# The order of the filling in a kernel of correlation attention and low-rank experts

### What is the reference?

```python
def _L0_cond_ref(x, A, B, adapter_ids):          # SCALING = 1, rank 16
    Bx = jnp.einsum('bni,bri->bnr', x, B[adapter_ids])
    return jnp.einsum('bnr,bor->bno', Bx, A[adapter_ids])

def _L0_attn_ref(x):                             # L = 1024, top_k = int(log(L)) = 6
    f = jnp.fft.rfft(xh, axis=-1)
    corr = jnp.fft.irfft(f * jnp.conj(f), n=L, axis=-1)
    weights, delay = jax.lax.top_k(corr, top_k)
    tmp_corr = jax.nn.softmax(weights, axis=-1)
    idx = (init_index + delay[..., None]) % L
    pattern = jnp.take_along_axis(xh[:, :, :, None, :], idx, axis=-1)
    return jnp.sum(pattern * tmp_corr[..., None], axis=-2)[:, 0]

def _L0_cond2_ref(x, weights, condition):
    return jnp.einsum('bct,bcd->bdt', x, weights[condition])

def _L0_ffn_ref(x, W_base, b_base, W_router, A_stack, B_stack):   # 8 experts, top 2, rank 16
    ...
    h = jnp.einsum('nd,erd->ner', xf, A_stack) * combine[..., None]
    return xf @ W_base.T + b_base + jnp.einsum('ner,eor->no', h, B_stack) * 2.0

x = x + _L0_attn_ref(_L0_cond_ref(x, A, B, itok_B_4_50))          # x: (64, 64, 1024) float32
x = x + _L0_ffn_ref(_L0_cond2_ref(x, cond2_weights, itok_B_0_15), ...)
```

### What was edited?

The program of three engines is reordered between the first weights and the first slot; the instructions are the same ones. On TensorE tile 0's correlation stands ahead of the second group's A and of tile 1's x; the transposes of w 4 and of tile 2's x ahead of the folds; tile 2's adapter_out ahead of the spectrum of A. On ScalarE eo_high(0) stands ahead of tile 0's y store, tile 1's and tile 2's y copy and store follow the square (tile 2's after exp), and fold_out comes later. On VectorE tile 0's search follows w_low(2), the folds follow the first rolled add, and the rolled adds and low parts are dealt out anew.

```diff
--- before.py
+++ after.py
@@ -773,33 +773,33 @@
             w_transposed(1)
             adapter_out0()
             w_transposed(2)
+            pe.wait_ge(back_l, 1)
+            correlation(0)
             a_transposed(1)
             x_transposed(1, 0)
             x_transposed(1, 1)
             b_times_x(1, 1, 0)
             bx_repeated(1)
-            pe.wait_ge(back_l, 1)
-            correlation(0)
 
             w_transposed(3)
             spectrum(1, 1, 0)
             adapter_out(1, 1)
+            w_transposed(4)
+            x_transposed(2, 0)
+            x_transposed(2, 1)
             pe.wait_ge(at_out, 4)
             fold_transposed(1)
-            w_transposed(4)
+            b_times_x(2, 2, 0)
+            bx_repeated(2)
             pe.wait_ge(ft_out, 2)
             bs_transposed()
-            x_transposed(2, 0)
-            x_transposed(2, 1)
-            b_times_x(2, 2, 0)
-            bx_repeated(2)
             correlation(1)
 
             w_transposed(5)
             spectrum(2, 2, 0)
+            adapter_out(2, 2)
             pe.wait_ge(bs_l, 1)
             a_spectrum(1, False)
-            adapter_out(2, 2)
             a_spectrum(1, True)
             w_transposed(6)
             w_transposed(7)
@@ -997,39 +997,39 @@
             w_high(1)
             act.wait_ge(back_l, 1)
             y_copy(0)
+            eo_high(0)
             y_store(0, 0)
             a_beside(1)
             w_high(2)
-            eo_high(0)
             x_out(1, -LAG)
             a_out(1)
             stack_high(1)
+            exp(0)
             side_by_side(b_side, b_st).then_inc(bst_side, 1)
 
             w_high(3)
             square(1)
-            exp(0)
-            fold_out(1)
-            w_high(4)
             y_copy(1)
             y_store(1, 1)
+            w_high(4)
+            x_out(2, -LAG)
             eo_high(1)
-            x_out(2, -LAG)
+            fold_out(1)
+            stack_high(2)
             act.wait_ge(st_ps, 2)
-            stack_high(2)
             copy(bs_hi[:, :].rearrange("q (p j) -> q j p", j=KC),
                  x_ps[:, :].rearrange("q (j p) -> q j p", j=KC)).then_inc(bs_h, 1)
 
             w_high(5)
             square(2)
             exp(1)
+            y_copy(2)
+            y_store(2, 2)
             a_high(1, 2, 0)
             spectrum_high(1)
             w_high(6)
+            eo_high(2)
             w_high(7)
-            y_copy(2)
-            y_store(2, 2)
-            eo_high(2)
             mixed_out(0)
             slots(slot, FILL)
 
@@ -1222,41 +1222,40 @@
             low(back_lo[:, :, :].rearrange("p a c -> p (a c)"), back_st[:, :],
                 back_hi[:, 0:4, :].rearrange("p a c -> p (a c)")).then_inc(back_l, 1)
             w_low(1)
+            eo_low(0)
             w_low(2)
-            eo_low(0)
+            dve.wait_ge(ident_in, 16)
+            top_delays(0, 0)
             bx_masked(1)
             stack_low(1)
-            folds_1(dve, 1)
-            folds_2(dve, 1)
-            folds_3(dve, 1)
-
-            dve.wait_ge(ident_in, 16)
-            top_delays(0, 0)
             weights(0)
             add_y(0)
             w_low(3)
             add_rolled(0, 0)
+            folds_1(dve, 1)
+            folds_2(dve, 1)
+            folds_3(dve, 1)
             w_low(4)
+            add_rolled(0, 1)
             eo_low(1)
             bx_masked(2)
-            add_rolled(0, 1)
+            add_rolled(0, 2)
             stack_low(2)
 
             top_delays(1, 1)
+            add_rolled(0, 3)
+            w_low(5)
             dve.wait_ge(bs_h, 1)
             low(bs_lo[:, :].rearrange("q (p j) -> q j p", j=KC), x_ps[:, :].rearrange("q (j p) -> q j p", j=KC),
                 bs_hi[:, :].rearrange("q (p j) -> q j p", j=KC)).then_inc(bs_l, 1)
-            add_rolled(0, 2)
-            w_low(5)
-            add_rolled(0, 3)
             add_rolled(0, 4)
-            spectrum_low(1)
-            w_low(6)
             weights(1)
             add_y(1)
-            w_low(7)
+            w_low(6)
+            spectrum_low(1)
             add_rolled(1, 0)
             eo_low(2)
+            w_low(7)
             mixed_low(0)
             add_rolled(1, 1)
             add_rolled(1, 2)
```

### What did one profiled run look like?

One profiled execution on the slowest core, in us unless ns is written; L12 is line 12 of the kernel. 1 busy time (PEld: TensorE's weight loads), 2 busy tenths in 40 slices (PEclk: granted clock), 3 DMA queues, 4 the chain that ended last, 5 costly groups with the idle time before them and its releaser, 6 DMA issues.

```text
span 811.9 us, 14450 instructions
## 1 busy us (share of the span) xinstructions
PE 767.7 (95%) x4828; PEld 655.3 (81%) x4828; DVE 614.1 (76%) x1397; ACT 367.6 (45%) x655; POOL 433.4 (53%) x446
## 2 busy tenths in 40 slices
PE   2975599999999999999999999999999999999997
PEld 1865588888888888888888888888888888888886
DVE  2246896887888788887888788887888788888842
ACT  3455435445554445445554445444554444444311
POOL 0014475575577644675577655674477655555410
PEclk9766899999999999999999999999999999999999
DMA  7749777887888988888887988887978978886621
GB/s 194 240 144 248 259 245 231 269 249 232 270 262 243 271 251 247 270 245 245 268 263 248 265 270 247 256 245 224 287 251 248 269 246 264 253 257 206 207 79 52
DMA packets 65662, 193.20 MB, mean 238 GB/s; under 512 B 13549, under 2 KB 23181, under 8 KB 62613
## 3 DMA queue, kind: packets, MB, share of 16 engines
q0 software_dynamic: 23040, 83.90, 35.3%
q1 hardware_dynamic: 31988, 72.93, 31.0%
q10 hardware_dynamic: 10560, 35.47, 11.2%
HBM read 117.55 MB, written 50.33 MB: 207 GB/s over the span
## 4 chain that ended last, share of the span: by engine, by line
PE 82%; DVE 6%; DMA 5%; ACT 2%; issue 2%; SPq 1%; POOL 1%; ACTq 0%; POOLq 0%; DVEq 0%
PE o_ps L522 45%; PE h_ps L661 7%; PE x_ps L650 6%; PE c_ps L522 5%; DMA rolled<-y_d,off 4%; PE t_ps L596 3%; PE t_ps L619 3%; PE x_ps L547 3%; PE x_ps L529 2%; PE t_ps L606 2%; PE t_ps L626 2%; DVE row L1099 2%; PE t_ps L522 1%; DVE eo_lo L1040 1%; PE t_ps L612 1%
## 5 line engine op out<-in xcount | busy, mean ns | idle before, releaser
L1296 POOL DMA_INDIRECT rolled<-y_d,off x160 | 166.1, 1038 | 288.4 <-DVE row L1099 163.2
L1099 DVE SCALAR_TENSOR_TENSOR row<-rolled,weight,row 128x1024 f32<-128x1024 f32 x160 | 224.9, 1405 | 15.4 <-DMA rolled<-y_d,off 9.2
L522 PE MATMUL o_ps<-wt_hi,x_hi 128*128 128x512 f32 x512 | 216.4, 423 | 0.6 <-ACT o_ps L915 0.6
L522 PE MATMUL o_ps<-wt_lo,x_hi 128*128 128x512 f32 x512 | 202.6, 396 | 0.0
L522 PE MATMUL o_ps<-wt_hi,x_lo 128*128 128x512 f32 x512 | 201.9, 394 | 0.0
L522 PEld LDWEIGHTS o_ps<-wt_hi,x_hi 128*128 128x128 f32 x512 | 96.4, 188 | 25.9 <-issue 5.7
L522 PEld LDWEIGHTS o_ps<-wt_hi,x_lo 128*128 128x128 f32 x512 | 96.2, 188 | 23.1
L522 PEld LDWEIGHTS o_ps<-wt_lo,x_hi 128*128 128x128 f32 x512 | 96.7, 189 | 15.7
L1319 POOL TENSOR_TENSOR turn<-turn 128x256 f32<-128x256 f32 x64 | 97.2, 1538 | 2.6
L661 PE MATMUL h_ps<-aw,turn 128*128 128x136 f32 x512 | 65.6, 282 | 0.0
L650 PEld LDWEIGHTS x_ps<-mix,row 128*128 128x128 f32 x512 | 62.0, 192 | 2.7
(11 more groups left out here) (167 smaller groups left out, 1409.8 us busy)
## 6 DMA issues: line engine op xcount, KB each, us to landing
y_d<-y ACTq DMA_DIRECT2D x64, 512.0 KB, 3.6
row<-in_x SPq DMA_DIRECT2D x32, 512.0 KB, 7.6
out<-row SPq DMA_DIRECT2D x32, 512.0 KB
adapter<-g_hi SPq DMA_DIRECT2D x62, 256.0 KB
adapter<-g_lo SPq DMA_DIRECT2D x31, 256.0 KB
r<-in_L_cond_A SPq DMA_DIRECT2D x60, 64.0 KB, 3.7
r<-in_L_cond_B SPq DMA_DIRECT2D x56, 64.0 KB, 5.4
rolled<-y_d,off POOLq DMA_INDIRECT x160
```

The costliest lines, as they stand in the source:

```text
L522: last = pe.matmul(dst, a, b, start=start and n == 0, stop=stop and n == len(todo) - 1, skip_group_check=seeded_dst)
L1099: dve.scalar_tensor_tensor(rows[:, :], from_buffer[:, :], weight[:, n:n + 1], rows[:, :], ALU.mult, ALU.add).then_inc(sum_step, 1)
L1296: pool.indirect_dma_start(out=rolled[at % RB][:, :], out_offset=None, in_=y2_d[u], in_offset=bass.IndirectOffsetOnAxis(ap=off[s % 2][:, n: ...
```

### What were the times without the change?

| what | value |
|---|---|
| time, median of three runs | 810.97 us (808.81 to 812.83) |
| the profiled execution | 813.78 us, its span 811.9 us |
| PE busy (matmul) | 767.7 us, 95% of the span |
| DVE busy | 614.1 us, 76% |
| POOL busy | 433.4 us, 53% |
| ACT busy | 367.6 us, 45% |
| PE busy in 40 to 50, 60 to 70, 90 to 100 us | 7.34, 4.41 and 4.03 us of 10 |
| PE busy in 150 to 200 us | 50.00 us of 50 |
| granted TensorE clock in 40 to 50, 70 to 80, 110 to 120 us | 0.50, 0.66 and 1.00 |

### What happened to the run time?

New time over old: 0.9928, so faster.

The changed kernel takes 805.61 us (median of 18 runs) where the kernel before takes 811.43 us in the same comparison: a ratio of 0.9928, 95% interval 0.9906 to 0.9949, so 0.7% faster. One of the 18 runs was a slow one of 2620.28 us, which the ratio leaves out. The profiled execution after took 804.64 us, with a span of 802.8 us.

What follows compares the result with a forecast made beforehand. TensorE was taken as the bound once the slots run, so only an earlier tile 2 correlation pays: eo_lo 4.1 us sooner, 810.97 - 4 = 807.0 us, range 802.5 to 811.5.

Steps and rivals of the forecast that it cites:

- the gain is made in the filling and stays: Before the first slot: TensorE bounds the slots, so time gained ahead of them should stay to the end almost whole.
- the first half: Tiles 0 and 1 in the filling: tile 0's search near 49.5 instead of 57.84 us, tile 1's some 4 us sooner.
- the last step: End of the filling: with tile 2's y stored early, its eo_lo ends near 94.8 us, 4.1 us sooner.
- part of it is lost again: Adapter spectrum: bs_lo behind a rolled add and w 5's low parts, so only 1.4 us sooner; g_hi stays near 88.59.
- 4 us forecast: Whole kernel: the 4.1 us gained at tile 2's eo_lo was to stay, 810.97 - 4 = 807 us.
- The feared case: ScalarE, held at tile 2's y, delays g_hi some 5 us, tile 2 follows later: 813 us; chance of slower 0.09.

Runs made afterwards that it cites:

- The middle part: Undone alone in the changed kernel (folds, their transposes on TensorE and tile 1's y copy back in their old places): ratio to the kernel before 0.9979.

### Why was the prediction right, and where a step missed?

The forecast was 807.0 us (802.5 to 811.5), faster by over 0.5% with a chance of one half; the measured median is 805.61 us for 811.43. Time, side and size came out, yet not all by the way that was forecast. Moments in this part are counted from the start of ScalarE's copy of tile 0's y, which stands ahead of everything that was moved (42.58 us in the trace before, 39.15 us in that of the changed kernel). Up to the repeat of tile 3's Bx two traces of the changed kernel differ by up to 1.6 us in them.

**The main cause.** Tile 0's search no longer stands behind tile 1's x and the folds, so VectorE gets sooner to all that follows in its program, and tile 1's search starts 5.4 us sooner, at 29.5 for 34.9 us. Every later milestone that counts moves with it: tile 2's search by 5.2 us, the moment at which TensorE repeats tile 3's Bx in the first slot by 5.4 us, the kernel by 5.8 us. It takes two parts of the change together. With tile 0's correlation and search put back behind tile 1's x the ratio to the kernel before was 0.9992; with the folds put back ahead of tile 0's weights, and tile 1's y copy behind w 4, it was 0.9979; with both left as in the change and only the last part put back (tile 2's y copy behind w 7, and bs_lo, the low parts of the expert stack, straight behind tile 1's search) it was 0.9942, for 0.9928 of the whole. The early search lets VectorE form tile 0's sum early; with the folds still between search and sum, the sum started 11.1 us behind the search for 5.8. From the sum to tile 1's search the changed kernel's chain is VectorE's own program, with the folds in it: 17.6 us, for 14.8 us before.

**Right: the gain is made in the filling and stays.** The forecast read TensorE as full in the slots. It has 0.6 us of idle time before the o_ps matmuls, the base matmul, before and after, and the two slots behind the third projection took 46.60 us before (195.43 - 148.83) and 46.60 after (187.49 - 140.89). From there to the end of the span it was 663.1 us before (811.9 - 148.83) and 661.9 and 666.4 us in two traces of the changed kernel (802.8 - 140.89, 805.3 - 138.87), so the slots as a whole show no change beyond their scatter.

**Right in kind, too small, and by another way: the first half.** Tile 0's search was forecast near 49.5 us, 6.9 us behind the y copy at 42.58 us, and came 6.1 behind it. Tile 1's search was to gain 4 us and gained 5.4. The way from the one to the other was to be tile 1's y, for which the early sum frees the buffer. The trace shows another: tile 1's y copy, done 16.5 us behind tile 0's, had waited for its own product on TensorE and is not on the chain to tile 1's search, which runs through VectorE until tile 1's eo_lo and tile 2's masked Bx (24.1 and 25.0 us). The adapter spectrum, TensorE's transform of the next group's A, was to start 1.4 us sooner and started 2.8 us sooner (76.80 - 39.15 for 83.00 - 42.58). The high part of it that ScalarE makes, g_hi, forecast to stay, came 1.5 us sooner (83.64 - 39.15 for 88.59 - 42.58).

**Wrong: the last step.** The forecast let part of the early gain be lost ("part of it is lost again"), had tile 2's early y win it back, and took the end of the filling, tile 2's correlation, for the moment that counts. A part was lost: the spectrum started at 37.7 us, and at 34.8 us with the last part of the change put back. But most of the gain does not come from tile 2's early y: with that last part put back the kernel kept 0.9942. Tile 2's correlation did start 5.8 us sooner (89.66 - 39.15 for 98.92 - 42.58), and 5.3 us of it are there without the early y (90.84 - 39.82). Nor does the end of that correlation count in full. The first projection, right behind it, came 7.2 us sooner and the kernel 5.8 us. In the first slot TensorE's repeat of tile 3's Bx needs a masked Bx from VectorE, which comes there only behind tile 2's search, and that search starts at 55.3 us with the last part and 55.2 us without, the repeat at 61.4 and 61.6 us. TensorE came 1.9 us sooner to its first projection, 1.4 us of it by a higher clock, and waited 2.7 us instead of 0.7.

**Luck in the size.** That 4 us forecast came near 5.8 us measured owes something to luck: the first half gained more than was forecast and carried through to the end, where the forecast had part of it lost and won back by tile 2's early y.

**The feared case.** The forecast's case against itself was that ScalarE would be held in front of tile 2's y copy and would delay g_hi by some 5 us. ScalarE did sit still there until tile 1's sum was done, 6.8 us, and yet g_hi came sooner: the wait was over at 79.67 us, before TensorE had the spectrum ready (76.80 + 6.52 = 83.32 us).

**What stays open.** A share of 0.1% for the last part is within the scatter, and as that part moves both tile 2's y and bs_lo, the worth of either alone is not known. The middle part was not timed alone either, nor the late folds without the earlier copy of tile 1's y. Nor is it settled what alone would shorten the first two slots. With GpSimd's low parts of A moved out of tile 2's search, TensorE's wait fell from 2.7 to 0.5 us, but GpSimd's bias add of tile 0 still held VectorE to nearly the same moment (76.2 for 76.6 us). The ratio was 0.9928, beside 0.9925 for the changed kernel on the same chip, each known only to some 2 us, so a gain of the 1.6 us hoped for is neither shown nor excluded.

### What carries over to other kernels?

In a filling, follow one tile's chain from engine to engine: an early result paid here only when the work that uses it was moved up as well, the search together with the folds; the early search alone gave a ratio of 0.9977, and the rest of the change without it 0.9992. Read from the trace which engine's program the chain runs through: a buffer that two tiles share need not be what ties them together. Check a stage's new end against the next thing that the bounding engine needs from another engine, not against its own last instruction; a stage that ends sooner may only wait longer. And before spans are compared, see how far two traces differ ahead of the first change: 3.4 of the 9.1 us here. Behind it, too, two traces of one kernel can differ, here by up to 1.6 us at one milestone.

### What did the runs show of the hardware that was not expected?

**VectorE and GpSimd held each other up.** In the changed kernel the step in_even (128x3) of tile 2's search took 1.82 us and ended at 97.76 us, just behind GpSimd's subtraction of 128x1024 (95.31 + 2.40 = 97.71 us); with that subtraction elsewhere it took 0.17 us. The Trainium skill's page "SBUF — State Buffer", section "Who interferes with whom", says that VectorE in a mode that uses both of its ports and GpSimd take a shared pair of ports in turn, for a whole instruction each. Which mode the step ran in no trace shows; the two times agree with what the page says, 1.82 and 0.17 us.

The late folds lost time too. The first of them in the kernel before and in the changed kernel, from the two timelines:

```profile
53.88 0.69 DVE L330 TENSOR_TENSOR r<-r 128x511 f32<-128x511 f32 x1
```

```profile
54.89 1.21 DVE L330 TENSOR_TENSOR r<-r 128x511 f32<-128x511 f32 x1
```

The thirteen folds took 3.9 us before (53.88 to 57.80) and 6.0 us after (54.89 to 60.87), where GpSimd was at tile 1's powers from 53.43 to 58.50 us. The same section of the Trainium skill's page says that a VectorE instruction with two inputs in SBUF contends with a GpSimd instruction that reads SBUF; these rows agree, 0.69 and 1.21 us. GpSimd lost as well: two products of 128x256 among tile 1's powers took 2.36 us beside the folds (from 54.32 us), two among tile 0's powers in the kernel before 1.41 us (from 39.76 us). So the move that paid also cost some 2 us on VectorE.

**The clock moved with the waits.** Tile 2's correlation and what follows ran at a granted clock of 0.50 (1.2 GHz) in 100 to 104 us of the trace before, after TensorE had been busy for only 1.08 of the 4 us ahead of it; in the changed kernel at 1.00 (2.4 GHz) in 88 to 92 us. From its first matmul to the first projection it is 3.1 us before (102.05 - 98.92) and 1.7 us after (91.39 - 89.66). With the last part of the change put back that correlation had waited again, and the same stretch took 3.1 us at 0.50 (93.97 - 90.84). The new wait in the first slot brought the reverse: the changed kernel, core 0, busy us and instructions of PE, PEld, DVE, ACT and POOL in each stretch, then PEclk, DMA share and GB/s:

```profile
96.00:100.00 4.00, 1.86 (x18) 1.05 (x6) 3.76 (x17) 0.31 (x2) 2.67 (x2) 1.00 0.74 197
100.00:104.00 4.00, 3.47 (x13) 2.89 (x13) 3.83 (x11) 0.75 (x4) 1.36 (x2) 0.62 0.94 212
```

TensorE was busy for 1.86 of 4 us, and then the clock was 0.62 for a stretch, with single o_ps matmuls of 0.63 us for 0.40.
